# First attention block: key and query norms as quadratic forms, earlier weight loads, and row statistics moved to the MLP

## The edit

1. In the first block the norm is computed as a quadratic form. With M = W W^T (scaled), half the squared norm of xW is x M x^T. The setup makes the lower triangle of M with two extra sets of TensorE products (`squares`). In a tile `form` multiplies x by M: for one half of the rows of M 512 columns, for the other half 256. VectorE multiplies the result by x with a running sum, then combines two numbers per row. ScalarE's squares are gone from this block, and so are the split of the key weights (WH, WL from S0) and the wait on it.
2. Weights, projection and bias of the first pair are asked for in the graph layer's block, and not at the first block's begin. Adding x and the output bias to ACC goes from one instruction ahead of the setup into the 25 key tiles of pair 0.
3. The row statistics of the fourth pair's query tiles move to the MLP: 5 tiles' ahead of it, the other 20 during its first three tiles. The MLP's first norm is computed in two parts accordingly.

```diff
+                sp.dma_start(pnA[:], proj.rearrange("(o p) k -> p o k", p=P)).then_inc(c_in, 16)
+                sp.dma_start(borA[:], bcast(bo, R, D)).then_inc(c_in, 16)
+                    sp.dma_start(bcA[:], bv.rearrange("h k -> (h k)").rearrange("(c p) -> p c", p=P)).then_inc(c_in, 16)
+                load_weights(sp, {"k": S0A, "q": S1A}, LASTA, WoSA, 0)
...
+                        def squares(k):
+                            for o in range(DT):
+                                for h in range(2):
+                                    for c_ in range(2):
+                                        last = pe.matmul(bank[6 + o][:, h * D:h * D + (o + 1) * P], WTs[k][:, 2 * h + c_, o * P:(o + 1) * P],
+                                                         WTs[k][:, 2 * h + c_, 0:(o + 1) * P], start=(c_ == 0), stop=(c_ == 1))
+                            last.then_inc(set_pe, 1)
...
+                    def form(to, par, B, high, low):
+                        for n, (x_, w_, k) in enumerate(((xtm, high, 1), (xtm, high, 0), (xtm, low, 1), (xtm, low, 0), (xtl, high, 0), (xtl, high, 1))):
+                            if n == 4:
+                                pe.wait_ge(xtl_full, done(B))
+                            if k:
+                                last = pe.matmul(to[0:R, :], one_pass(x_[:, par, k, :]), one_pass(w_[:, k, :]), start=(n == 0), stop=(n == 5), skip_group_check=True)
+                            else:
+                                pe.matmul(halves(to[0:R, :])[:, :, 0, :], one_pass(x_[:, par, k, :]), one_pass(halves(w_[:, k, :])[:, :, 0, :]),
+                                          start=False, stop=False, skip_group_check=True)
...
-                                products(bank[0], par, B, WH, WL).then_inc(pj_full, 1)
+                                (form if first else products)(bank[0], par, B, WH, WL).then_inc(pj_full, 1)
...
-                        v.wait_ge(c_in, 48)
-                        v.tensor_tensor(ACC[:], XN[:, :, 0:D], bor[:].unsqueeze(1).to_broadcast([R, T, D]), ALU.add)
...
+                            if first and not last_(t):
+                                v.wait_ge(pj_full, done(B))
+                                for h in range(2):
+                                    form = bank[0][0:R, h * D:(h + 1) * D - 1]
+                                    last = v.scalar_tensor_tensor(out=form, in0=form, scalar=1.0, in1=row(XN, t)[:, 0:D - 1], op0=ALU.mult, op1=ALU.mult,
+                                                                  accum_out=sq[:, par, h:h + 1])
+                                last.then_inc(nsq_full, 1)
+                                v.wait_ge(nsq_full, done(B))
+                                v.scalar_tensor_tensor(out=nsq[:, par, :], in0=sq[:, par, :], scalar=-1.0, in1=bank[0][0:R, D - 1::D], op0=ALU.mult, op1=ALU.subtract).then_inc(pj_used, 1)
...
                                 v.wait_ge(eh_full, done(B - g * T))
+                                v.tensor_tensor(one_pass(EBL[:, par, :]), EB[:, par, :], EBH[:, par, :], ALU.subtract)
                                 v.tensor_copy(one_pass(XH[:, par, 0:D + 1]), row(XN, t)).then_inc(xh_full, 1)
                                 v.wait_ge(xh_full, B - g * T + 1)
-                                v.tensor_tensor(one_pass(XL[:, par, 0:D + 1]), row(XN, t), XH[:, par, 0:D + 1], ALU.subtract)
-                                v.tensor_tensor(one_pass(EBL[:, par, :]), EB[:, par, :], EBH[:, par, :], ALU.subtract).then_inc(el_full, 1)
+                                v.tensor_tensor(one_pass(XL[:, par, 0:D + 1]), row(XN, t), XH[:, par, 0:D + 1], ALU.subtract).then_inc(el_full, 1)
+                            if first and ph == 0 and g == g0 and not last_(t):
+                                v.tensor_tensor(row(ACC, t), row(XN, t)[:, 0:D], bor[:], ALU.add)
...
-                                if g == PAIRS - 1:
-                                    v.wait_ge(att_used, done(Q - 1))
-                                    v.bn_stats(row(s6, t - 1), acc).then_inc(st_done, 1)
...
+                for t in range(GT):
+                    stats(t, ACC[:, t, :])
+                spread_(0, 0, 1e-6, GT)
...
+                    if t < 3:
+                        for k in range(GT + 7 * t, min(GT + 7 * (t + 1), T)):
+                            stats(k, ACC[:, k, :])
+                        if t == 2:
+                            spread_(0, 1, 1e-6, T)
+                    elif t < 14:
+                        if t == 3:
+                            scales(0, 1)
+                        head((t - 2) // 3, (t - 2) % 3)
```

More of the change, by code:

```diff
@@ L173, in build, with load_weights @@
         eT_psum = sem("eT_psum"); one_row = sem("one_row")
+        projT = sb("projT", [P, DT, D])
+        zr = sb("zr", [1, P]); zw = sb("zw", [1, D + 2])
+        heldA = ExitStack()
+        S0A, S1A = sb("S0A", [P, DT, PW], ctx=heldA), sb("S1A", [P, DT, PW], ctx=heldA)
+        LASTA = {k: sb(f"last{k}A", [P, PW], ctx=heldA) for k in "kq"}
+        WoSA, bcA, borA = sb("WoSA", [P, 4, D], ctx=heldA), sb("bcA", [P, 16], ctx=heldA), sb("borA", [R, D], ctx=heldA)
+        pnA = sb("pnA", [P, DT, D], ctx=heldA)
+        wk_in = sem("wk_in"); wq_in = sem("wq_in"); wp_in = sem("wp_in"); c_in = sem("c_in")
+        def load_weights(sp, WS, LAST, WoS, g):
+            head_cols = lambda w_: w_.rearrange("(o p) h k -> p o (h k)", p=P)[:, :, PW * g:PW * (g + 1)]
+            last_row = lambda w_: bass.AP(w_.tensor, (D - 1) * 2 * D * PAIRS + PW * g, [[0, P], [1, PW]])
+            sp.dma_start(WS["k"][:], head_cols(Wk)).then_inc(wk_in, 16)
+            sp.dma_start(LAST["k"][:], last_row(Wk)).then_inc(wk_in, 16)
+            sp.dma_start(WS["q"][:], head_cols(Wq)).then_inc(wq_in, 16)
+            sp.dma_start(LAST["q"][:], last_row(Wq)).then_inc(wq_in, 16)
+            for k, b_, loaded in (("k", bk, wk_in), ("q", bq, wq_in)):
+                sp.wait_ge(loaded, 48 * g + 32)
+                sp.dma_start(WS[k][P - 1:P, DT - 1, :], b_.rearrange("h k -> (h k)")[PW * g:PW * (g + 1)].rearrange("(a k) -> a k", a=1)).then_inc(loaded, 16)
+            sp.dma_start(WoS[:], Wo.rearrange("h k d -> (h k) d").rearrange("(c p) d -> p c d", p=P)[:, 4 * g:4 * g + 4, :]).then_inc(wp_in, 16)
         with ExitStack() as ctx:
@@ L258, in _ @@
                     sp.dma_start(er_dram[0:1, 0:1], padd[:, 0:1]).then_inc(er_ready, 16)
+                sp.dma_start(pnA[:], proj.rearrange("(o p) k -> p o k", p=P)).then_inc(c_in, 16)
+                sp.dma_start(borA[:], bcast(bo, R, D)).then_inc(c_in, 16)
+                with nc.allow_non_contiguous_dma("bias columns"):
+                    sp.dma_start(bcA[:], bv.rearrange("h k -> (h k)").rearrange("(c p) -> p c", p=P)).then_inc(c_in, 16)
+                load_weights(sp, {"k": S0A, "q": S1A}, LASTA, WoSA, 0)
                 for k in range(5):
@@ L675, in build @@
         passed = sem("passed")
[L677 to L689, removed]
         def mixer_block(first):
@@ L707, in mixer_block @@
                 KVO = mk("KVO", [P, 4, D + 1])
-                bc = mk("bc", [P, 16]) if first else bcB
+                bc = bcA if first else bcB
                 bcp = mk("bcp", [P, 4])
-                LAST = {k: mk(f"last{k}", [P, PW]) for k in "kq"} if first else LASTB
+                LAST = LASTA if first else LASTB
                 less = mk("less", [P, 1])
@@ L762, in mixer_block @@
                 last_ = lambda t: isinstance(t, int) and t == T
-                SV, SA, SPE = 7, 2, 7
+                SV, SA, SPE = (lambda g, a_=a_, b_=b_: a_ * g if first else 2 * a_ + b_ * (g - 2) for a_, b_ in ((8, 7), (3, 2), (9, 7)))
+                more_ = 1 if first else 0
+                QF = {(0, 0): SCALE ** 2 / 2, (1, 0): SCALE ** 2, (1, 1): SCALE ** 2 / 2}
+                halves = lambda ap: ap.rearrange("p (h b c) -> p h b c", h=2, b=2)
                 @block.sync
                 def _(sp):
[L768 to L774, removed]
                     head_cols = lambda w_, g: w_.rearrange("(o p) h k -> p o (h k)", p=P)[:, :, PW * g:PW * (g + 1)]
@@ L787, in _ @@
                     if first:
-                        weights(g0)
-                    if first:
                         targets(0, 1)
                     for g in (g0, g0 + 1):
-                        sp.wait_ge(set_pe, SPE * g + 1)
-                        sp.wait_ge(k_split, g + 1)
+                        sp.wait_ge(set_pe, SPE(g) + 1)
+                        if not first:
+                            sp.wait_ge(k_split, g - 1)
                         sp.dma_start(WS["v"][:], head_cols(Wv, g)).then_inc(wv_in, 16)
@@ L894, in setup @@
                                     for c_ in range(2):
-                                        last = pe.matmul(bank[2 * i_ + o][:, h * D:(h + 1) * D], WTs[k][:, 2 * h + c_, o * P:(o + 1) * P],
+                                        last = pe.matmul(bank[to + o][:, h * D:(h + 1) * D], WTs[k][:, 2 * h + c_, o * P:(o + 1) * P],
```

(85 more changed lines are left out.)

50 lines of the change are left out of this document (25 added, 25 removed).

## What the kernel has to compute

```python
scale = KD ** (-0.25)
q = (jnp.einsum('bsd,dhk->bshk', inputs, Wq) + bq) * scale
k = (jnp.einsum('bsd,dhk->bshk', inputs, Wk) + bk) * scale
def _phi(x, proj):
    u = jnp.einsum('bshd,md->bshm', x, proj)
    sq = 0.5 * jnp.sum(jnp.square(x), axis=-1, keepdims=True)
    return jnp.exp(u - sq) * (1.0 / np.sqrt(M)) + EPS_ATT
phi_q = _phi(q, proj); phi_k = _phi(k, proj)
...
out1 = _layernorm(inputs + attn_out, g1, beta1)
h = jax.nn.relu(out1 @ W1 + bias1)
```

## Where the time went without the edit

| what | us |
|---|---|
| time, median of 3 runs (2000.99 to 2006.69) | 2004.64 |
| the profiled execution: its own time, its span | 2008.62, 2007.0 |
| busy over the span: TensorE, VectorE, ScalarE, GpSimd | 1673.9, 1259.7, 862.3, 933.8 |
| first block, key tile: TensorE begins one tile at 260.64 and the next at | 265.17 |
| first block, query tile: TensorE's transposes begin at 362.35; ScalarE reads them at | 363.11 |
| ScalarE, mean of one: exponential of a head (L1097); copy to EBH (L1102); PT (L1076); PTH (L1080) | 0.472; 0.632; 0.589; 0.621 |
| VectorE, mean of one: EBL (L1259); XH (L1256); XL (L1258); PTL (L1223) | 0.684; 0.319; 0.429; 0.679 |
| VectorE, mean of one: product and sum of 256 columns out of a bank (L1266); row statistics (L1273) | 0.483; 0.427 |
| VectorE: ACC from XN and the bias, all tiles at once (L1125), begins at 176.38 | 6.82 |
| VectorE: first subtraction on the weights (L1135) begins at | 187.46 |
| TensorE, setup of a pair: 8 products of 128 x 256 in f32 (L895), 192.40 to 196.38 | 3.98 |
| MLP, 1593 to 1619: busy TensorE, busy VectorE, of 26.00 | 26.00, 24.70 |

### Its profile

How to read it: one execution, slowest core, us unless ns; L and a number is a source line. 1 busy time by engine, 2 the same in 40 slices (tenths; PEclk the granted TensorE clock), 3 DMA queues, 4 the chain that set the end, 5 groups by cost and what they waited for, 6 DMA issues and landing times. The chain is left out here.

```text
span 2007.0 us, 35007 instructions
## 1 busy us (share of the span) xinstructions
PE 1673.9 (83%) x8829; PEld 1355.6 (68%) x8830; DVE 1259.7 (63%) x3243; ACT 862.3 (43%) x2388; POOL 933.8 (47%) x1060
## 2 busy tenths in 40 slices
PE   1902996999998996999999999998999794539996
PEld 0602775777777875788777777886676573538885
DVE  3686444455545558566677765666776898636775
ACT  1430663664665665333333323332333244535552
POOL 0204777777777720566565535664555000421222
PEclk9955998999999997999999999999999896569998
DMA  3074112111111111222332254226222441473420
GB/s 85 8 134 132 25 30 59 27 27 28 30 30 26 27 22 43 74 84 83 98 89 76 72 167 137 84 84 142 69 64 69 107 100 39 111 198 120 146 88 24
DMA packets 150897, 153.25 MB, mean 76 GB/s; under 512 B 72421, under 2 KB 124066, under 8 KB 150838
## 3 DMA queue, kind: packets, MB, share of 16 engines
q1 hardware_dynamic: 107396, 84.00, 15.9%
q0 software_dynamic: 41760, 67.94, 14.0%
q10 hardware_dynamic: 1684, 0.65, 0.2%
HBM read 123.35 MB, written 32.44 MB: 78 GB/s over the span
## 5 line engine op out<-in xcount | busy, mean ns | idle before, releaser
L842 POOL DMA_INDIRECT GACC<-sj_dram,idxT x416 | 412.1, 991 | 135.3 <-issue 135.3
L1214 DVE TENSOR_TENSOR GACC<-bank,GACC 125x265 f32 x416 | 179.5, 431 | 211.5 <-PE bank L946 122.2
L946 PE MATMUL bank<-RSB,PD 128*125 128x265 f32 x832 | 234.7, 400 | 25.5 <-DVE GACC L1214 25.4
L853 POOL DMA_INDIRECT G1B<-ft_dram,sidxB x208 | 208.4, 1002 | 88.4 <-issue 47.5
L853 POOL DMA_INDIRECT G0B<-ft_dram,sidxB x208 | 200.9, 966 | 94.1 <-issue 53.2
L946 PEld LDWEIGHTS bank<-RSB,PD 128*125 128x125 f32 x832 | 149.0, 188 | 85.5 <-DVE GACC L1214 58.9
L1087 ACT ACTIVATE WqTB<-bank 125x256 f32<-125x256 f32 x200 | 75.0, 380 | 235.0 <-PE bank L954 235.0
L1087 ACT ACTIVATE WqTA<-bank 125x256 f32<-125x256 f32 x200 | 75.0, 381 | 122.8 <-PE bank L954 120.3
L1097 ACT ACTIVATE WqTB<-bank,nsqB 125x256 f32<-125x256 f32 x200 | 84.0, 471 | 92.3 <-PE bank L954 92.3
L1996 POOL DMA_INDIRECT out_dram<-O,ids x32 | 34.4, 1074 | 189.1 <-DVEq L2156 181.8
L1228 DVE TENSOR_REDUCE GACC<-bank 128x96 f32 (+1 forms) x104 | 26.9, 259 | 136.2 <-PE bank L939 136.2
(11 more groups left out here) (541 smaller groups left out, 4752.9 us busy)
## 6 DMA issues: line engine op xcount, KB each, us to landing
RBA<-rel_dram SPq DMA_DIRECT2D x104, 125.0 KB
buf_dram<-ZB SPq DMA_DIRECT2D x32, 257.0 KB, 8.4
W1e<-in_L_ffn_w_dram SPq DMA_DIRECT2D x8, 1024.0 KB, 7.2
W2e<-in_L_ffn_w_dram SPq DMA_DIRECT2D x8, 1024.0 KB, 10.9
GACC<-sj_dram,idxT POOLq DMA_INDIRECT x416, 2.5
BR<-buf_dram POOLq DMA_DIRECT2D x8, 516.0 KB, 7.3
BE<-buf_dram SPq DMA_DIRECT2D x8, 512.0 KB, 4.4
G0B<-ft_dram,sidxB POOLq DMA_INDIRECT x208
```

The source lines that it names most:

```text
L842: pool.indirect_dma_start(out=SJ[:, u, :], out_offset=None, in_=sj_dram, in_offset=bass.IndirectOffsetOnAxis(ap=idxT[:, u:u + 1], axis=0)) ...
L853: pool.indirect_dma_start(out=G[par][:, k, :], out_offset=None, in_=ft_dram, in_offset=bass.IndirectOffsetOnAxis(ap=sidx[:, par, k:k + 1], ...
L946: pe.matmul(bank[6 + k % 2][0:R, 0:265], OH[:, par, k, :], RS[:, par, k, :], start=True, stop=True).then_inc(o_full, 1)
L1214: v.tensor_tensor(acc, bank[6 + k % 2][0:R, 0:265], acc, ALU.add).then_inc(o_used, 1)
```

## A guess before measuring

TensorE was taken to set the first block's loops, with the norm closing a loop through VectorE. Terms: -15 loops, -11 earlier start, +11 setups, -13 last query loop, +9 MLP, -19 or a little more: 1983 us, range 1965 to 1997.

## Timing with the edit

New time over old: 0.9931, so faster.

The changed kernel took 1988.52 us (median of 4 runs, 1986.82 to 1989.65), the kernel before 2003.05 us beside it (4 runs). The ratio is 0.9931, with a 95% interval of 0.9913 to 0.9949: faster by 0.5 to 0.9%. Run once more with the experiments it took 1988.34 us, ratio 0.9918 (0.9899 to 0.9938).

A forecast was written before the change was run, and what follows sets the result against it.

The forecast's parts named there:

- 15 us gained in the loops: First block's tiles: pair 0's keys lose 3 us, pair 1's gain 6, the 50 query tiles gain 12 to 15.
- Start of the first setup: Ahead of the first block: with weights there and the 6.8 us sum gone, the setup starts about 11 us sooner.
- Setups: Each of two setups, TensorE busy throughout, gets two sets of squares of 2.8 us each: 11 us lost.
- Last query loop: Pair 3's 24 query tiles, 188.7 us with row statistics against 171.8 in pair 2 without: 13 us gained.
- MLP +9: MLP takes the statistics: 5 tiles' ahead (2.1 us), then 20 (8.5) and a second spread, some slack: 9 us lost.
- Key tiles of pair 0: First block: loop through VectorE's norm 4.3 us, 4.65 with the ACC sum, against 4.53 before: 3 us lost.
- Key tiles of pair 1: First block: loop through VectorE's norm of 4.3 us a tile, without pair 0's ACC sum, against 4.53: 6 us gained.
- Query tiles: First block: loop of transposes, PT, PTH, PTL, products, exponentials about 4.7 us against 5.0: 12 to 15 us gained.

## Afterwards

### Why the prediction was right, and where its steps were off

The forecast was 1983 us, with a range of 1965 to 1997, against the 2004.6 known then, so 21.6 less (its terms add up to 19); 1988.5 was measured, 14.5 less than the kernel before beside it. The main cause of the gain is the two smaller moves. Weights asked for in the graph layer, and the sum on ACC out of the way, let the first setup start 10.7 us sooner, and taking the row statistics out of the last query loop shortened it by 13.8 us; the MLP took some 8 back. With both moves kept and the quadratic forms left out the kernel took 1991.9 us, 12.7 less than the kernel before; with the forms it took 1988.3. No run has one of the two moves alone; their shares are read from the stretches. The forms, most of the diff, brought 3.6 us, which is not clear of noise: they save about 20 us in the loops (13.4 in the keys, 5.1 in the queries of pair 0, 1.3 in those of pair 1 up to VectorE's last sum), cost 11.3 us in the two setups, and with them GpSimd's gathers take longer and then end the block.

The forecast had the forms at 15 us gained in the loops and 11 lost in the setups, 4 in all. That this came so near was in part luck: the keys gained 10 us more than forecast and the queries 6 to 9 less, and a wait at the block's end was left out. Step by step:

- Start of the first setup, forecast 11 us sooner: 10.7 measured. Before, VectorE took 6.8 us for the sum on ACC and then stood idle for 3.3 us for a transfer; no run shows what each of the two moves ahead of the setup gives alone.
- Setups, forecast 11 us longer by two sets of squares of 2.8 us in each: 11.3 measured, and a set takes 2.8 us, as the row shows. The working behind it (3.98 us with half of the products halved) makes 3.0, so the size was nearer than its sum.

```profile
186.25 2.78 PE L913 MATMUL bank<-WkTA 128*128 128x128 f32 x16
```

- Last query loop, forecast -13, MLP +9: -13.8 and +8.1. The statistics are 0.43 us long and began 0.16 us after the end of the sum ahead of them (1442.06 to 1442.22 in a tile of before), and the loop lost just that, 0.58 us a tile, with them gone: VectorE was on its path. The MLP's opening, ahead of the stretch in which TensorE is busy nearly throughout, is 4 us longer; no run takes the other 4 apart.
- Key tiles of pair 0, forecast 4.65 us, above the 4.53 of before, so a loss of 3: measured 4.23, a gain of 5.3. This term was mis-sized in its direction. The sum added whole durations, though VectorE starts its next instruction before the last one's recorded end: the sum on ACC is 0.42 us long, and the next product starts 0.34 us after it; the two products of 0.42 and 0.46 us start 0.34 apart. From one EBL (VectorE's low part of the exponentials) to the next there are 4.23 us, and not the 4.65 of the durations. The loop through VectorE and ScalarE is real: ScalarE waited for VectorE's norm in 24 of 25 tiles, 56.7 us in all. It just comes out where TensorE's own work is: in pair 1, without the sum on ACC, a tile takes 4.20 us.
- Key tiles of pair 1, forecast 6 us gained: 8.1.
- Query tiles, forecast 4.7 us a tile and 12 to 15 us in 50 tiles: 4.88 us, and 6.4 us gained up to VectorE's last sum (5.1 and 1.3). This step missed a loop. The forecast counted the loop through PTL (VectorE's low part of the turned queries), form and exponential, which takes about 4.5 us. But TensorE's sequencer, which feeds it instructions, walks through row loads and tests for 1.8 us, or 2.3 with the loop's branch, from the wait for PTL to the next transposes, and in every second tile that makes 5.18 us. Before, TensorE's own work of 4.96 us a tile hid the walk, but for 0.16 us in the tile with the branch. With VectorE's form products put ahead of PTL, and PTL so 0.9 us later, the tiles grew from 4.88 to 5.75 us, which shows that this chain holds them.
- Not in the forecast at all: the end of the first block. Before, VectorE was last there and went on 0.3 us later. In the change it waited 3.8 us in one execution and 16.4 in another, for GpSimd's gathers and a drain of 6.3 us behind them. The rows of before had the warning: gathers to 719.1, drained at 728, against a block that ended at 753.1. That was 25 us of slack. In the change VectorE was done with the block 15 to 24 us sooner, and GpSimd 13 to 17 us later (1.019 us a gather against 0.991, starting no sooner than before), and the slack was gone. With 24 of the 416 gathers left out, and nothing else changed, the kernel took 1982.5 us, 6 less.
- The handovers from keys to queries took 4.4 us more in the profiled execution. Of these 3.6 are in pair 1, where the granted clock fell to half, from 596.7 on, for 10.2 us. The windows view of that stretch, with a clock of 0.73, and of the same stretch in the repeated run, with full clock:

```profile
591.00:610.00 19.00, 14.64 (x71) 11.96 (x70) 10.18 (x25) 4.08 (x7) 14.81 (x14) 0.73 0.10 16
```
```profile
583.00:603.00 20.00, 15.44 (x99) 12.66 (x98) 13.71 (x36) 5.55 (x10) 15.43 (x16) 1.00 0.15 22
```

  In the repeated run of the same kernel that handover took 9.3 us, as before the change. But it is not an accident of one execution either: the handover took 12.9 us, with half clock for 10.2, also with 24 gathers left out and with the row numbers loaded later, 10.7 with the form products ahead of PTL, and 9.3 in both kernels without the forms, one execution of each. What brings the clock down there is open. In the change itself the loss was hidden behind the gathers: the block ended at 741.9 us with it and at 745.4 without.

Why the gathers get longer with the forms is half answered by the traces. In the key loop of pair 0 the 25 gathers that run beside the forms' products alone take 0.944 us each, as undisturbed ones do; the 31 beside EBL, XH, XL or the sum on ACC take 1.28, against 1.02 beside the same instructions in the kernel without the forms. The Trainium skill, page "SBUF — State Buffer", section "SBUF: two separate sides", says that a shared pair of ports is locked for a whole instruction, by VectorE or by GpSimd, when VectorE's is in a two-port mode or, against a GpSimd operation that reads SBUF, has two inputs in SBUF. The trace agrees: EBL, XL and the sum on ACC have two inputs in SBUF, and the forms' products, with one input in a bank, leave the gathers as they are. Why the same instructions cost a gather more in the change is open: they come in another order, EBL first and right ahead of the form products, and every 4.2 instead of 4.5 us, and no run took these apart.

### What to carry to other kernels

Before the longest engine of a stage is made faster, look at the queue that runs beside the whole stage and at the barrier behind it: here 25 us of slack in GpSimd's gathers were the most that the first block could give. A loop of waits is summed by distances between starts, not by durations (4.23 us here against 4.65), and the sequencer's own walk between two waits (branch, register loads) belongs into it whenever TensorE's rows say "issue". And what a loop with VectorE on its path gains by losing an instruction can be read from a twin loop that lacks it, as pair 2 was for pair 3.

### What the runs showed of the hardware

- A loop of TensorE's sequencer that loads four row numbers costs 1.8 us from one wait to the next, and 2.3 us with the loop's branch: the load itself 0.33 us, the tests of one number 0.29. In the kernel before, with 4.96 us of TensorE's own work in a tile, all but 0.16 us of it was hidden; with 4.65 us it was not.
- At full clock, halving the columns of a product halves its distance to the next one: 512 columns 0.23 us, 256 columns 0.12, also where the 256 are two runs of 128 in a bank.
- A VectorE product with a running sum out of a bank costs 0.42 us and a further record of 0.14 us for the sum, but the next product starts 0.34 us after it, and a plain addition of 256 columns has the same distance of 0.34, so the running sum cost nothing there.
- GpSimd's drain at the end of the first block took 6.33 us after its 416 gathers, before the change as after it, and 4.37 us after 392.
- A gather took 0.944 us beside VectorE's products with one input in a bank, and up to 1.44 beside a run of its instructions on SBUF, most of them with two inputs there.
